# Four stacked graph layers on one core: order of work at the opening, at the layer changes and in the last tile

### What is the reference?

```python
h = relu(layernorm(x)); deg = adj.sum(1) + 1
x = x + concat([h, adj @ (h @ neigh_W.T) / deg]) @ lin_W.T                   # layer 0
h = relu(layernorm(x))
x = x + relu(top700(tanh(adj * adj)) @ (tanh(h @ W_proj + b) @ W_gcn) + b)   # layer 1
h = relu(layernorm(x)); node = h @ W1
x = x + relu(adj @ einsum("nk,nkf->nf", node, h @ W2) + node @ b)            # layer 2
h = relu(layernorm(x)); A = adj * dinv[:, None] * dinv[None, :]              # layer 3
h1 = h @ w1 + b1; n1 = layernorm(relu(A @ h1) + h1, g1, be1)                 # 3A
h2 = n1 @ w2 + b2; n2 = layernorm(relu(A @ h2) + n1, g2, be2)                # 3B
h3 = n2 @ w3 + b3; x = x + layernorm(relu(A @ h3) + n2, g3, be3)             # 3C
```

### Which lines change?

The two weight factors are fetched by SyncE's queue behind the first tile of x, where ScalarE's queue fetched them. In the opening the statistics of the third tile come before the low factors, the first row is turned before the second weight product, and the positive counts of the first matrix half come later. At the layer changes rows, high cuts, low cuts, squarings and low halves change places, the third layer's weights are split one tile sooner, and TensorE turns the last row and multiplies it at other blocks. Scaling a row in layer 3 takes two operations where it took three. The last tile of 3C goes into one region, its high matmuls are split into two of 256 columns, and the shift is added to x ahead of it.

```diff
+            sp.dma_start(R[:, T - 4:T - 2, :], neigh_w...).then_inc(w0_in, 16)          # behind X[:, 0:1]
+            sp.dma_start(R[:, T - 2:T, :], lin_wt[F:2 * F, :]...).then_inc(w0_in, 16)
-            act.dma_start(R[:, T - 4:T - 2, :], neigh_w...).then_inc(w0_in, 16)
-            act.dma_start(R[:, T - 2:T, :], lin_wt[F:2 * F, :]...).then_inc(w0_in, 16)
...
+        def one_region(p, k):
+            return p == LAYER3C and k is LAST
...
 # ScalarE, opening
+            turned0(first)
             act.wait_ge(wc_done, 2)
             nc.scalar.activation(WHI[:, 1, 0:F], pwc[1][:, 0:F], ACT.Copy).then_inc(w_hi, 1)
-            turned0(first)
 # ScalarE, into layer 1
-                    cut_some(LAYER1, HB, HB + 6)
+                    cut_some(LAYER1, HB, HB + 9)
                     turned(LAYER0, LAST)
+                    cut_some(LAYER1, HB + 9, T - 2)
                     dense_2(LAYER0, prev)
-                    cut_some(LAYER1, HB + 6, T - 1)
+                    cut_some(LAYER1, T - 2, T - 1)
+                    squashed(LAYER1, first.next(), 0)
                     dense_1(LAYER0, LAST)
-                    squashed(LAYER1, first.next(), 0)
+                    hi(LAYER1, first.next(), 0)
 # ScalarE, tile steps
-                        if old:
+                        if isinstance(k.t, int) and k.t == 1:
+                            row(p, k.prev())
+                            squashed(p, k.next(), 0)
+                        elif old:
                             squashed(p, k.next(), 0)
                             row(p, k.prev())
...
                         hi(p, k.next(), 0)
+                        turned(p - 1, LAST)
                         if p != LAYER3A:
                             row(p - 1, LAST)
-                        turned(p - 1, LAST)
                         next_high(p - 1, LAST)
+                        weights_hi(p)
                         hi(p, k.next(), 1)
 # VectorE, sums
+                    if one_region(p, k):
+                        dve.wait_ge(lo_used, PRIME + 2 * (n + 1))
+                        dve.wait_ge(out_ready, T - 1)
+                        total = main_of(k.s)
+                    else:
+                        dve.wait_ge(cross_ready, past(p, AFTER) + t + 1)
+                        nc.vector.tensor_tensor(SUM[:, :], main_of(k.s), CROSS[:, :], ALU.add).then_inc(sum_ready, 1)
...
+                        total = SUM[:, :]
 # VectorE, scaled
+                nc.vector.scalar_tensor_tensor(out=SUM2[:, :], in0=Y[:, :], scalar=MV[:, 0:1], in1=gain_of(p)[:, :],
+                                               op0=ALU.subtract, op1=ALU.mult).then_inc(zg_ready, 1)
+                dve.wait_ge(zg_ready, m + 1)
                 dve.wait_ge(rstd_done, n + 1)
-                nc.vector.tensor_scalar(SUM2[:, :], Y[:, :], MV[:, 0:1], column(RSTD, k.t), ALU.subtract, ALU.mult)...
-                nc.vector.tensor_tensor(SUM2[:, :], SUM2[:, :], gain_of(p)[:, :], ALU.mult).then_inc(zg_ready, 1)
+                def with_std(out, shift):
+                    return nc.vector.scalar_tensor_tensor(out=out, in0=SUM2[:, :], scalar=column(RSTD, k.t), in1=shift,
+                                                          op0=ALU.mult, op1=ALU.add)
...
-                    nc.vector.tensor_tensor(ROW[:, :], SUM2[:, :], shift_of(p)[:, :], ALU.add).then_inc(row_ready, 1)
+                    with_std(ROW[:, :], shift_of(p)[:, :]).then_inc(row_ready, 1)
+                elif one_region(p, k):
+                    dve.wait_ge(x_shifted, 1)
+                    with_std(XL[:, k.t, :], XL[:, k.t, :]).then_inc(out_ready, 1)
 # VectorE, opening
-            first_stats(0, FIRST - 1)
+            first_stats(0, FIRST)
             ...  # low factor 0
+            turned0(first)
             ...  # low factor 1
-            turned0(first)
             ...  # low part of W
-            first_stats(FIRST - 1, AHEAD)
+            first_stats(FIRST, AHEAD)
 # VectorE, into layer 1
-                    cut_some(LAYER1, 4, 8)
                     dense(LAYER0, prev)
-                    cut_some(LAYER1, 8, HB)
+                    cut_some(LAYER1, 4, HB)
                     lo(LAYER1, first, 1)
-                    cut_some(LAYER1, HB, HB + 3)
+                    squared(LAYER1, first.next(), 0)
                     turned(LAYER0, LAST)
-                    cut_some(LAYER1, HB + 3, T - 2)
-                    squared(LAYER1, first.next(), 0)
+                    cut_some(LAYER1, HB, T - 2)
                     dense(LAYER0, LAST)
 # VectorE, first tile of a pass of layer 3
-                        lo(p, k, 1)
+                        if p == LAYER3A:
+                            lo(p, k, 1)
                         scaled(p - 1, LAST)
                         next_low(p - 1, LAST.prev())
                         turned(p - 1, LAST)
+                        if p != LAYER3A:
+                            lo(p, k, 1)
                         dense(p - 1, LAST)
                         next_low(p - 1, LAST)
                         lo(p, k.next(), 0)
+                        weights_lo(p)
 # VectorE, end
+            nc.vector.tensor_tensor(XL[:, LAST.t, :], SHIFT[:, :], XL[:, LAST.t, :], ALU.add).then_inc(x_shifted, 1)
             sums(LAYER3C, LAST)
             scaled(LAYER3C, LAST)
 # TensorE
-                        if p <= LAYER1:
+                        if p <= LAYER1 or one_region(p, k):
                             w = F + 2 if p == LAYER0 else F
-                            nc.tensor.matmul(pacc[s][:, 0:w], lhs, H[:, b, 0:w], start=begin, stop=False)
+                            high = H[:, b, 0:w] if p <= LAYER1 else high_part(p, b)
+                            nc.tensor.matmul(pacc[s][:, 0:w], lhs, high, start=begin, stop=False)
...
-            TURN_AT = {LAYER1: 6, LAYER3A: 1, LAYER3B: 7, LAYER3C: 7}
-            DENSE_AT = {LAYER1: 11, LAYER3A: 6}
-            DENSE_LOW_AT = {LAYER3B: 3, LAYER3C: 3}
+            TURN_AT = {LAYER1: 6, LAYER3A: 1, LAYER3B: 3, LAYER3C: 3}
+            DENSE_AT = {LAYER1: 11, LAYER3A: 6, LAYER3B: 11, LAYER3C: 11}
...
             weight_product(0)
-            weight_product(1)
             pe.wait_ge(ident_set, 4)
             turn0(Tile(0, 0))
+            weight_product(1)
...
                     part(LAYER1, k, 1, True, blocks=(0, HB - 2))
+                    dense_b(LAYER0, LAST)
                     high_low(1, 0, HB - 2)
-                    dense_b(LAYER0, LAST)
```

More of the change, by code:

```diff
@@ L258, in build @@
             sem("st_done"), sem("mv_done"), sem("ve_done"), sem("rstd_done"), sem("nm_done"), sem("nmr_done"))
-        z_ready, zg_ready = sem("z_ready"), sem("zg_ready")
+        zg_ready = sem("zg_ready")
         row_ready, row_kept = sem("row_ready"), sem("row_kept")
@@ L280, in build @@
         ein_done, ein_added = sem("ein_done"), sem("ein_added")
-        out_ready, out_done = sem("out_ready"), sem("out_done")
+        out_ready, out_done, x_shifted = sem("out_ready"), sem("out_done"), sem("x_shifted")
         x_out, xl_in = [sem("x_out0"), sem("x_out1")], [sem("xl_in0"), sem("xl_in1")]
@@ L432, in _ @@
             sp.dma_start(X[:, 0:1, 0:F], xs[:, 0:1, :]).then_inc(x_in[0], 16)
+            sp.dma_start(R[:, T - 4:T - 2, :], neigh_w.rearrange("(a p) f -> p a f", p=P)).then_inc(w0_in, 16)
+            sp.dma_start(R[:, T - 2:T, :], lin_wt[F:2 * F, :].rearrange("(a p) f -> p a f", p=P)).then_inc(w0_in, 16)
             sp.dma_start(X[:, 1:FIRST, 0:F], xs[:, 1:FIRST, :]).then_inc(x_in[1], 16)
@@ L576, in _ @@
         def _(act):
-            act.dma_start(R[:, T - 4:T - 2, :], neigh_w.rearrange("(a p) f -> p a f", p=P)).then_inc(w0_in, 16)
-            act.dma_start(R[:, T - 2:T, :], lin_wt[F:2 * F, :].rearrange("(a p) f -> p a f", p=P)).then_inc(w0_in, 16)
             act.sem_inc(lo_ready, RAW_PRIME)
@@ L887, in step @@
                     if p == LAYER1:
-                        if old:
+                        if isinstance(k.t, int) and k.t == 1:
+                            row(p, k.prev())
+                            squashed(p, k.next(), 0)
+                        elif old:
                             squashed(p, k.next(), 0)
                             row(p, k.prev())
-                        hi(p, k.next(), 0)
+                        if old:
+                            hi(p, k.next(), 0)
                         if old:
@@ L914, in step @@
                         cross(p, k.prev())
-                    if p in L3 and isinstance(k.t, int) and k.t == 1:
-                        weights_hi(p)
                     if p in AFTER and p != LAYER3C and beyond(k.t - 1):
@@ L941, in _ @@
                 tiles(act, step)
-            cross(LAYER3C, LAST)
             dense_1(LAYER3C, LAST)
@@ L1008, in sums @@
                 else:
-                    dve.wait_ge(cross_ready, past(p, AFTER) + t + 1)
-                    nc.vector.tensor_tensor(SUM[:, :], main_of(k.s), CROSS[:, :], ALU.add).then_inc(sum_ready, 1)
```

(62 more changed lines are left out.)

### What did one profiled run look like?

How to read it: one execution, slowest core, us unless ns; L and a number is a source line. 1 busy time by engine, 2 the same in 40 slices (tenths; PEclk the granted TensorE clock), 3 DMA queues, 4 the chain that set the end, 5 groups by cost and what they waited for, 6 DMA issues and landing times.

```text
span 2238.6 us, 42716 instructions
## 1 busy us (share of the span) xinstructions
PE 2217.5 (99%) x13735; PEld 1962.7 (88%) x13735; DVE 1717.0 (77%) x3452; ACT 880.2 (39%) x1148; POOL 302.3 (14%) x357
## 2 busy tenths in 40 slices
PE   9999999999999999999999999999999999999998
PEld 6999998999988888888888888888888888888887
DVE  7878778999876666666667767677777777778887
ACT  6444447777720000000013444444444444443432
POOL 5000002555500000000000000000000000002221
PEclk9999999999999999999999999999999999999999
DMA  4544443555310000000103554555455545456664
GB/s 142 178 152 152 152 148 117 173 174 179 120 45 15 20 10 19 10 19 10 71 0 111 171 190 165 195 167 174 162 180 175 165 162 172 163 180 221 216 211 137
DMA packets 66173, 292.29 MB, mean 131 GB/s; under 512 B 7344, under 2 KB 24112, under 8 KB 66096
## 3 DMA queue, kind: packets, MB, share of 16 engines
q1 hardware_dynamic: 55408, 281.60, 38.0%
q10 hardware_dynamic: 10688, 9.83, 1.3%
HBM read 284.59 MB, written 6.82 MB: 130 GB/s over the span
## 4 chain that ended last, share of the span: by engine, by line
PE 95%; DVE 3%; issue 1%; ACT 1%; DMA 0%; POOL 0%; ACTq 0%; DVEq 0%; POOLq 0%
PE bank L1449 31%; PE bank L1483 27%; PE bank L1494 20%; PE bank L1479 7%; PE bank L1480 7%; PE bank L1535 1%; DVE LO L981 1%; PE bank L1509 0%; PE bank L1603 0%; PE bank L1564 0%; DVE RAW L973 0%; DMA R<-in_lin_wt 0%; ACT H L699 0%; DVE H L1112 0%; DVE RAWX L973 0%
## 5 line engine op out<-in xcount | busy, mean ns | idle before, releaser
L1449 PE MATMUL bank<-EHI,H 128*128 128x512 f32 x1664 | 521.1, 394 | 0.5 <-DVE ELO L1294 0.5
L1304 DVE SCALAR_TENSOR_TENSOR ACC<-bank,NODE,ACC 128x256 f32<-128x256 f32 x806 | 353.5, 480 | 176.4 <-PE bank L1449 160.7
L1449 PEld LDWEIGHTS bank<-EHI,H 128*128 128x128 f32 x1664 | 312.6, 188 | 74.1 <-DVE ACC L1304 1.0
L568 POOL TENSOR_TENSOR RSTD<-VE,HALF 128x1 f32 (+1 forms) x130 | 130.4, 1003 | 1782.6 <-DVE VE L1029 1782.6
L1494 PE MATMUL bank<-H,LO 128*128 128x256 f32 (+1 forms) x2704 | 359.0, 283 | 0.3 <-DVE LO L981 0.3
L1494 PEld LDWEIGHTS bank<-H,LO 128*128 128x128 f32 x2704 | 339.0, 189 | 5.3 <-DVE LO L981 0.8
L1483 PE MATMUL bank<-H,HI 128*128 128x512 f32 x1352 | 333.7, 396 | 0.7 <-DVE H L1119 0.7
L1483 PE MATMUL bank<-LOW_HIGH,HI 128*128 128x512 f32 x1352 | 331.0, 394 | 0.7 <-DVE LOW_HIGH L1119 0.7
L606 ACT ACTIVATE HI<-RAW 128x1664 fp32r<-128x1664 f32 x156 | 248.5, 1593 | 209.0 <-PE bank L1483 132.5
L1449 PE MATMUL bank<-ELO,H 128*128 128x512 f32 x832 | 327.3, 393 | 0.0
L1479 PE MATMUL bank<-H,HI 128*128 128x258 f32 (+1 forms) x1326 | 325.1, 286 | 0.5 <-ACT HI L606 0.5
(11 more groups left out here) (178 smaller groups left out, 2549.2 us busy)
## 6 DMA issues: line engine op xcount, KB each, us to landing
RAW<-in_adjb SPq DMA_DIRECT2D x156, 832.0 KB, 4.5
RAWX<-in_adjb SPq DMA_DIRECT2D x52, 832.0 KB, 4.4
RAWY<-in_adjb SPq DMA_DIRECT2D x52, 832.0 KB, 4.6
RAWZ<-in_adjb SPq DMA_DIRECT2D x52, 832.0 KB, 4.5
EW<-in_e_w SPq DMA_DIRECT2D x16, 512.0 KB, 3.5
adj_top<-X ACTq DMA_DIRECT2D x26, 128.0 KB, 4.4
XL<-adj_top SPq DMA_DIRECT2D x26, 128.0 KB, 4.2
out<-XL ACTq DMA_DIRECT2D x26, 128.0 KB, 2.5
```

The source lines that it names most:

```text
L568: nc.gpsimd.tensor_tensor(column(RSTD, k.t), column(VE, k.t), HALF[:, 0:1], ALU.pow).then_inc(rstd_done, 1)
L1304: nc.vector.scalar_tensor_tensor(out=ACC[:, t, :], in0=source, scalar=column(NODE[:, t, :], 2 * i + k), in1=ACC[:, t, :], op0=ALU.mult, op ...
L1449: mm = nc.tensor.matmul(psum, lhs(l, a), rhs(r, a), start=a == 0 and i == 0, stop=a == C - 1 and i == 2)
```

### How long did it take before?

| what | value |
|---|---|
| time, median of 3 runs (lowest, highest) | 2245.58 us (2243.62, 2247.33) |
| the profiled execution: its time / its span | 2240.39 us / 2238.6 us |
| TensorE (PE) busy | 2217.5 us, 99% |
| VectorE (DVE) busy | 1717.0 us, 77% |
| ScalarE (ACT) busy | 880.2 us, 39% |
| mean granted clock of TensorE | 0.999 |
| one low half of the matrix on VectorE (L981) | mean 1887 ns, x156 for one of its sources |

### What was predicted before the run?

TensorE was taken as the bound, busy 2217.5 of 2238.6 us. Layer changes 2.8, opening 1.5 and end 2.2 us sum to 6.5, kept as 6 us: 2239.6 us forecast, range 2235.5 to 2243.8 us.

### Did it help?

The edit saved 0.64% of the run time.

| | before | after |
|---|---|---|
| time, median (lowest, highest) | 2245.51 us (2243.62, 2247.33) | 2230.32 us (2230.22, 2230.86) |
| ratio, with its 95% interval | | 0.9936 (0.9924 to 0.9948) |
| profiled execution: time / span | 2240.39 / 2238.6 us | 2230.22 / 2228.4 us |
| mean granted clock of TensorE in it | 0.999 | 1.0 |

A forecast was written before the change was run, and what follows sets the result against it.

The forecast's parts named there:

- Only idle time at the edges can be taken away.: Whole kernel: TensorE is busy 2217.5 of 2238.6 us, so at most about 21 us idle can be gained.
- At full granted clock.: Whole kernel: TensorE's busy 2217.5 us of a 2238.6 us span were taken to run at full granted clock.
- The opening, 1.5 us: Opening: third tile's statistics start some 3 us sooner, closing TensorE's hole behind the first projection by about 1.5 us.
- The changes into 3A to 3C, 0.7 us: Last layer's changes: turning a row after its chain lost two operations saves TensorE's 0.7 us wait for three rows.
- The change into layer 1, 2.1 us: Layer change: an earlier row takes most of a 1.8 us wait, reordered cuts of H perhaps half of 1.4 us.
- the 2.8 us named for all changes: All layer changes: shorter TensorE waits for ScalarE's late row, cuts of H and last layer's rows, together 2.8 us.
- The end, 2.2 us: Serial end: copy and sum go, 0.88 us; one of four operations behind the root remains, 1.3 us; together 2.2 us.
- The way to no gain: Late layer changes and opening: low halves (1.887 us) delay TensorE, x behind factors takes opening's gain; within 0.2% 0.35, slower 0.05.
- The end point named for this way, 2246.5 us: Whole kernel: time near which it would end if low halves delayed TensorE and the opening's gain were lost.

### Why the forecast had the direction right and less than half of the size

6 us were forecast and 15.2 us measured. No single part made it; taken back or put in one at a time:

| part | forecast | measured |
|---|---|---|
| scaling rows of 3A and 3B in two operations | not a term of its own | 4.2 us (taken back: 2234.53; alone in the kernel before: 2240.98 instead of 2245.20) |
| opening | 1.5 us | 3.6 us (taken back: 2233.90) |
| orders at the changes into 3A, 3B, 3C | 0.7 us, as waits for rows | 3.1 us (taken back: 2233.44) |
| orders at the change into layer 1 | 2.1 us | 1.5 us (taken back: 2231.82) |
| one region and shorter end | 2.2 us | 1.9 us, by the two traces only |

The main causes are the shorter row scaling, 4.2 us, and the opening, 3.6 us, followed by the orders at the changes into 3A to 3C. The five add up to 14.3 of the 15.2 us, but not cleanly: the 3.6 and the 3.1 us each hold about 1.5 us from a fall of TensorE's clock at the change into layer 1, which neither of these two parts touches. Split the other way, 10.2 us are waits, by the two first traces; the other 5 us fit what the usual execution of the kernel before loses at TensorE's lower clock.

- **"Only idle time at the edges can be taken away."** This is the step that failed first. It took TensorE's 99% busy as a bound, so that the middle of the passes could give nothing. But in ordinary tiles of 3B every second projection waited some 0.28 us for the low part of its turned row, which VectorE made only after a low half of 1.88 us that itself followed the three-operation row. Pairs of tiles took 20.30 us before and 20.02 us after; with the shorter scaling alone in the kernel before they took 20.02 us too. Such a wait does not show in the rows of the matmuls, because a matmul is drawn until its pipelined end, over the start that came late. It did show in the profile before, as 14 waits of the weight loads, 3.2 us in all, ten of them in these tiles. The Trainium skill, under "Perfetto Trace Analysis", "Identifying the Most-Contended Engine", warns of the measure that the forecast used: matmul occupancy is not a good measure of how close TensorE is to its limit. The trace agrees: with busy 99% before and after, 3.2 us came out of the ordinary tiles of 3B.
- **"At full granted clock."** That held for the one profiled execution, which took 2240.39 us where the median was 2245.58 us. The 5 us between them were a sign that the traced execution was not the usual one. A second trace of the unchanged kernel, at 2247.14 us, lost 3.5 us in the opening and 2.9 us at the change into layer 1. At that change, and behind the opening's holes, the clock was granted at half, 1.2 GHz, for a time (mean 0.66 in 15 to 20 us, 0.57 in 364 to 368 us). Of the 3.5 us, 1.8 us came ahead of those holes, where the weight product took 3.78 us instead of 1.99.
- **The opening, 1.5 us.** The forecast was that the hole behind the first projection closes, and that the new queue of the factors costs nothing. The hole did close by 1.3 us (from the first projection's start to the second's it takes 2.98 us, not 4.30). But the queue cost that gain: the factors stand ahead of x, x's rest was asked for at 6.45 us instead of 5.27 and landed at 16.37, and TensorE waited 1.3 us there. By waits alone the opening brought nothing in the first two traces (0.05 us lost); in the other three traces with the new opening it lies between 0.1 us lost and 0.5 us gained. What it brought was mostly the clock. Of the four profiled executions with the old opening (the kernel before twice, the row scaling alone, the opening taken back) three had a fall of the clock between 14 and 20 us, and two of these three the slow weight product as well; of the four with the new opening none had either. With the opening taken back the loss is 1.7 us there and 1.5 us at the change into layer 1, where the clock fell too.
- **The changes into 3A to 3C, 0.7 us.** Only TensorE's waits for the rows were counted there. With these orders taken back, the trace shows 2.1 us in the three changes. Most of that stood in the same list before, as two waits for the low part of a row at the changes into 3B and 3C, and was left out without a reason:

```profile
PE bank L1483 <- DVE H L1119: 0.7, 1, 0.7
PE bank L1483 <- DVE LOW_HIGH L1119: 0.7, 1, 0.7
```

  Both are gone after, and came back with the old orders. The rest of the 3.1 us came in that trace with a fall of the clock at the change into layer 1.
- **The change into layer 1, 2.1 us** of the 2.8 us named for all changes: near enough, 1.5 us, and 1.8 us by the trace with these orders taken back.
- **The end, 2.2 us**: 1.9 us. The operations at both ends of the shorter chain take 0.48 us where 0.42 us had been counted, and GpSimd's root between them took 0.72 us instead of 0.55.
- **The way to no gain** had two parts. Low halves behind the turned row, late by about 1.9 us, did not come about: at the changes into 3B and 3C the weight loads wait 0.26 us each for a low half. x behind the factors did come about in the first two traces, where it took the opening's gain. The end point named for this way, 2246.5 us, does not follow from the forecast's own terms: without the opening's gain and with 1.9 us lost at each of two changes, 2.8 + 2.2 - 3.8 = 1.2 us would still be gained, which is near 2244.4 us.

Still open is why the clock falls at the change into layer 1 in some executions and not in others. It did in the second trace of the kernel before, with the row scaling alone put in, with the layer-3 orders taken back and with the opening taken back; it did not in the first trace of the kernel before, nor in that of the kernel after, nor with the row scaling or the layer-1 orders taken back. Open as well is why the weight product ran at half its pace in two of the four traces with the old opening.

### What carries over to other kernels?

A high busy share of TensorE doesn't rule out small waits in every tile. Compare the distance between the same matmul of successive tiles with that of the tightest tile, read the waits of TensorE's weight loads beside those of its matmuls, and look for an operand that ends just ahead of the matmul which reads it. Where the profiled execution is clearly faster than the median, it is another case than the usual one: look at the granted clock of a second trace before costing idle time from the first.

### What did the runs show of the hardware that was not expected?

- Short holes can cost more than their length. In the second trace of the kernel before, with holes of 0.8 and 1.2 us, TensorE did 14 instructions in 10 to 15 us, against 22 after, and was then granted half its clock for part of 15 to 20 us, mean 0.66; matmuls of 512 columns followed one another every 0.43 us instead of 0.23 us. The first trace of before had the same 14 instructions and kept the clock, so the same program goes either way.
- The granted clock in the view of stretches does not show a slow start. From 0 to 10 us it is 1.00 in both traces of the kernel before, yet the eight matmuls of the weight product took 1.99 us in one and 3.78 us in the other.
- GpSimd's inverse root of one column took 2.15 us when it ran beside a low half of VectorE, and 0.72 us at the end, where VectorE did a short operation. In after:

```profile
2216.32 1.89 DVE L989 TENSOR_TENSOR LO<-RAWZ,HI 128x1664 fp32r<-128x1664 f32 x1
2216.47 2.15 POOL L574 TENSOR_TENSOR RSTD<-VE,HALF 128x1 f32<-128x1 f32 x1 [6.94 <-DVE VE L1043]
```

  The Trainium skill, "SBUF — State Buffer", "Who interferes with whom", has a VectorE instruction with two inputs in SBUF contend with a GpSimd instruction that reads SBUF. The rows agree: the root ends 0.41 us after the low half (2218.21 to 2218.62). So a low half between the statistics and the scaling can delay a row twice, by itself and by the root behind it. Before, VectorE waited 0.44 us more for the root at this place:

```profile
2227.12 0.41 DVE L1047 TENSOR_SCALAR SUM<-Y,MV,RSTD 128x256 f32<-128x256 f32 x1 [0.44 <-POOL RSTD L568]
```

  After, the first of the two scaling operations does not need the root and fills that time.
